# First node stage of a graph network: sent sums added on VectorE, x loaded feature-major, received sums stored in long runs

**Profile.** One profiled execution on the slowest core, in us unless ns is written; L12 is line 12 of the kernel. 1 busy time (PEld: TensorE's weight loads), 2 busy tenths in 40 slices (PEclk: granted clock), 3 DMA queues, 4 the chain that ended last, 5 costly groups with the idle time before them and its releaser, 6 DMA issues. The chain is left out here.

```text
span 4034.3 us, 87146 instructions
## 1 busy us (share of the span) xinstructions
PE 2603.3 (65%) x27690; PEld 2054.7 (51%) x27690; DVE 2768.8 (69%) x6543; ACT 1310.4 (32%) x2946; POOL 2817.7 (70%) x2423
## 2 busy tenths in 40 slices
PE   0677777777777674888866777775777776233232
PEld 0555555555555553666645555554555555233232
DVE  3455555555555555556648888886999998688887
ACT  0233333333333332544434444442333333111111
POOL 2477777777777774777767776765777775777775
PEclk9777777777777776999988887887888889565565
DMA  8566666666666665677743444444767775223322
GB/s 311 123 134 135 134 129 137 131 130 128 138 134 131 128 129 98 144 160 161 160 109 96 112 111 104 110 111 131 195 186 192 198 190 159 64 67 72 70 69 58
DMA packets 1022870, 532.46 MB, mean 132 GB/s; under 512 B 720786, under 2 KB 947549, under 8 KB 1021174
## 3 DMA queue, kind: packets, MB, share of 16 engines
q1 hardware_dynamic: 906728, 421.15, 40.8%
q0 software_dynamic: 111456, 83.89, 14.4%
q10 hardware_dynamic: 4622, 26.62, 1.6%
HBM read 318.17 MB, written 213.26 MB: 132 GB/s over the span
## 5 line engine op out<-in xcount | busy, mean ns | idle before, releaser
L2463 POOL DMA_INDIRECT sent_sum<-x_all,m_scat_idx x392 | 646.1, 1648 | 271.3 <-DMA sent_sum<-x_all,m_scat_idx 153.2
L3239 POOL DMA_INDIRECT f_h_rows<-h_t,f_index x441 | 491.1, 1114 | 193.6 <-issue 123.3
L2978 POOL DMA_INDIRECT f_rows<-y_t,f_index x441 | 451.7, 1024 | 164.0 <-issue 123.7
L3498 POOL DMA_INDIRECT f_rows<-z_t,f_index x441 | 441.0, 1000 | 167.3 <-issue 132.3
L2451 POOL DMA_INDIRECT x_all<-in_x,m_idx x392 | 429.5, 1096 | 176.3 <-issue 105.7
L534 PE MATMUL bank<-f_rows,f_S 128*128 128x64 bf16 x1127 | 179.2, 237 | 406.5 <-DVE f_third L2227 378.2
L534 PE MATMUL bank<-f_third,f_S 128*128 128x64 bf16 x3381 | 437.8, 217 | 0.0
L534 PE MATMUL bank<-f_rest,f_S 128*128 128x64 bf16 x3381 | 437.6, 218 | 0.0
L2774 DVE TENSOR_TENSOR x_all<-bank,m_r_parts 128x512 f32<-128x512 f32 x147 | 82.0, 558 | 482.8 <-ACT m_r_parts L2621 482.8
L534 PEld LDWEIGHTS bank<-f_third,f_S 128*128 128x128 bf16 x3381 | 373.3, 114 | 0.0
L534 PEld LDWEIGHTS bank<-f_rest,f_S 128*128 128x128 bf16 x3381 | 372.1, 114 | 0.5
(11 more groups left out here) (293 smaller groups left out, 7767.2 us busy)
## 6 DMA issues: line engine op xcount, KB each, us to landing
f_w_rows<-w_t SPq DMA_DIRECT2D x49, 576.0 KB, 4.7
sent_sum<-x_all ACTq DMA_DIRECT2D x12, 2096.0 KB, 31.7
m_src_row<-in_src_lin SPq DMA_DIRECT2D x49, 512.0 KB, 3.8
w_t<-x_all SPq DMA_DIRECT2D x49, 512.0 KB
f_own<-own_t SPq DMA_DIRECT2D x98, 256.0 KB
h_t<-f_h_out SPq DMA_DIRECT2D x98, 256.0 KB
z_t<-f_z_out SPq DMA_DIRECT2D x98, 256.0 KB
m_in_parts<-parts_t SPq DMA_DIRECT2D x49, 432.0 KB, 4.2
```

The costliest lines, as they stand in the source:

```text
L2463: pool.indirect_dma_start(sent_sum[k], bass.IndirectOffsetOnAxis(ap=scat_idx[e.h][:, t:t + 1], axis=0), rows_b[e.h][:, t, :], None, comput ...
L2978: pool.indirect_dma_start(in_rows[b.h][:, k, :], None, y1_t, bass.IndirectOffsetOnAxis(ap=sums.index[b.h][:, k:k + 1], axis=0)).then_inc(r ...
L3239: pool.indirect_dma_start(h24_rows[b.h][:, k, :], None, h24_t, bass.IndirectOffsetOnAxis(ap=sums.index[b.h][:, k:k + 1], axis=0)).then_inc ...
L3498: pool.indirect_dma_start(in_rows[b.h][:, k, :], None, z3_halves, bass.IndirectOffsetOnAxis(ap=sums.index[b.h][:, k:k + 1], axis=0)).then_ ...
```

**Old kernel.**

- median time of 3 runs: 4039.62 us
- profiled execution: 4036.46 us, span 4034.3 us
- busy share: PE, DVE, ACT, POOL: 65%, 69%, 32%, 70%
- mean granted TensorE clock: 0.795
- DMA packets: 1022870, 532.46 MB, mean 132 GB/s
- received sums stored (message stage), 49 times: from 199.6 to 1580.0 us
- received sums loaded (first node stage), 49 times: from 1590.0 to 2063.7 us

**Computes.**

```python
def _L0_gnn_ref(nodes, edges, senders, receivers, We1, be1, We2, be2, Wn1, bn1, Wn2, bn2):
    edge_in = jnp.concatenate([edges, nodes[senders], nodes[receivers]], axis=-1)
    e = jax.nn.relu(edge_in @ We1 + be1) @ We2 + be2
    sent_agg = jax.ops.segment_sum(e, senders, num_segments=N_NODES)
    recv_agg = jax.ops.segment_sum(e, receivers, num_segments=N_NODES)
    node_in = jnp.concatenate([nodes, sent_agg, recv_agg], axis=-1)
    n = jax.nn.relu(node_in @ Wn1 + bn1) @ Wn2 + bn2
    return nodes + n
...
x = _layernorm(x + _L0_gnn_ref(x, edge_attr_64, src, dst, ...), axis=-1)
x = _layernorm(x + _L1_gnn_ref(x, edge_index, edge_weight, L1_gnn_W, L1_gnn_b), axis=-1)
x = _layernorm(x + _L2_gnn_ref(x, edge_attr_16, ...), axis=-1)
x = _layernorm(x + _L3_gnn_ref(x, edge_weight, ...), axis=-1)
```

**Modification.**

- The message stage stores a group's received sums into a new table `received_t`, in which each partition's 8 rows of 64 lie next to each other (2 KB in one run), through `own_rows` and not `rows_of`.
- The first node stage loads the two sent tables' rows into separate tiles. VectorE adds them (`summed`) at the start of its step, one group ahead, and the sum and the received rows are transposed together: eight transposes and one copy a group.
- x is loaded as rows for the residual, and once more feature-major (64 partitions) from the input `x_T`, which goes straight into the hidden product with the first 64 rows of the weights. These two loads have semaphores of their own.

The diff:

```diff
--- before.py
+++ after.py
@@ -199,6 +199,7 @@
         z3_t = table("z3_t", 2 * D)
         f3_t = table("f3_t", D)
         own1_t, own3_t = [nc.dram_tensor(f"own{n}_t", (WIDE_GROUPS * P, WIDE * D), f32).ap() for n in (1, 3)]
+        received_t = nc.dram_tensor("received_t", (WIDE_GROUPS * P, WIDE * D), f32).ap()
         w5_t = table("w5_t", 2 * D, ROWS + WINDOW)
         parts_t = nc.dram_tensor("parts_t", (ROWS + WINDOW, 3 * D), bf16).ap()
         edge_dst_t = nc.dram_tensor("edge_dst_t", (WIDE_GROUPS, WIDE * P), bf16).ap()
@@ -1920,26 +1921,27 @@
         def first_node_stage():
             with ExitStack() as c:
                 s = c.enter_context(phase_semaphores(nc, "f0_", (
-                    "weights", "scaled", "safe", "root", "degrees", "deg_link", "loaded0", "loaded1", "transposed", "in_T", "hidden", "hidden_T",
+                    "weights", "scaled", "safe", "summed", "root", "degrees", "deg_link", "loaded0", "loaded1", "x_loaded0", "x_loaded1", "transposed", "in_T", "hidden", "hidden_T",
                     "out", "x1", "x1_psum", "x1_T", "tenth", "conv", "moved", "biased", "kept", "own", "centred", "square", "var", "std",
                     "link", "pool_link", "stored0", "stored1", "sp_passed")))
                 rows, numbers = wide_buffers(c, "f0_")
                 norm = Norm(rows, numbers)
                 loaded = [s[f"loaded{h}"] for h in range(2)]
                 stored = [s[f"stored{h}"] for h in range(2)]
-
-                inp, received = rows("in", 2 * D, 2), rows("received", 2 * D, 2)
+                x_loaded = [s[f"x_loaded{h}"] for h in range(2)]
+
+                inp, sent_1, received = rows("in", D, 2), rows("sent_1_", D, 2), rows("received", 2 * D, 2)
                 biased, x1, moved, own = rows("biased", D, 2), rows("x1_", D, 2), rows("moved", D, 2), rows("own", D, 2)
                 v, scaled, tenth = rows("v"), rows("scaled"), rows("tenth")
                 degree, safe = [c.enter_context(nc.sbuf_tensor(f"f0_{n}", [P, WIDE_GROUPS * WIDE], f32)) for n in ("degree", "safe")]
                 positive = c.enter_context(nc.sbuf_tensor("f0_positive", [P, WIDE_GROUPS * WIDE], f32))
-                inT = c.enter_context(nc.sbuf_tensor("f0_inT", [P, WIDE * P], f32))
+                xT = [c.enter_context(nc.sbuf_tensor(f"f0_xT{h}", [D, WIDE * P], f32)) for h in range(2)]
                 receivedT = c.enter_context(nc.sbuf_tensor("f0_receivedT", [P, WIDE * P], f32))
                 hidT = c.enter_context(nc.sbuf_tensor("f0_hidT", [HID, WIDE * P], f32))
                 x1T = c.enter_context(nc.sbuf_tensor("f0_x1T", [P, WIDE // 2 * P], f32))
                 Wpair = c.enter_context(nc.sbuf_tensor("f0_Wpair", [P, 2, D], f32))
                 b_conv = c.enter_context(nc.sbuf_tensor("f0_b_conv", [P, D], f32))
-                in_psum, received_psum, hid_psum, out_psum, pair_psum = wide_bank[0], wide_bank[1], wide_bank[2], bank[6], bank[7]
+                received_psum, hid_psum, out_psum, pair_psum = wide_bank[1], wide_bank[2], bank[6], bank[7]
                 block = c.enter_context(nc.Block())
 
                 @block.sync
@@ -1947,13 +1949,18 @@
                     def load(b):
                         if b.at(-2).exists:
 
-                            sp.wait_ge(s["biased"], b.g - 1)
                             sp.wait_ge(s["transposed"], b.g - 1)
                             sp.sem_inc(s["sp_passed"], 1)
-                        sp.dma_start(inp[b.h][:, :, 0:D], rows_of(io["x"], b.g)).then_inc(loaded[b.h], 16)
-                        sp.dma_start(inp[b.h][:, :, D:2 * D], rows_of(sent_sum[0], b.g)).then_inc(loaded[b.h], 16)
-                        sp.dma_start(received[b.h][:, :, 0:D], rows_of(sent_sum[1], b.g)).then_inc(loaded[b.h], 16)
-                        sp.dma_start(received[b.h][:, :, D:2 * D], rows_of(recv_sum, b.g)).then_inc(loaded[b.h], 16)
+                        sp.dma_start(received[b.h][:, :, 0:D], rows_of(sent_sum[0], b.g)).then_inc(loaded[b.h], 16)
+                        sp.dma_start(sent_1[b.h][:], rows_of(sent_sum[1], b.g)).then_inc(loaded[b.h], 16)
+                        sp.dma_start(received[b.h][:, :, D:2 * D], own_rows(received_t, b.g)).then_inc(loaded[b.h], 16)
+                        if b.at(-2).exists:
+
+                            sp.wait_ge(s["biased"], b.g - 1)
+                            sp.wait_ge(s["hidden"], b.g - 1)
+                            sp.sem_inc(s["sp_passed"], 1)
+                        sp.dma_start(inp[b.h][:], rows_of(io["x"], b.g)).then_inc(x_loaded[b.h], 16)
+                        sp.dma_start(xT[b.h][:], io["x_T"][:, bass.ds(b.g * (WIDE * P), WIDE * P)]).then_inc(x_loaded[b.h], 16)
 
                     def store(b):
                         sp.wait_ge(s["moved"], b.g + 1)
@@ -1982,21 +1989,21 @@
                         if b.at(-1).exists:
 
                             pe.wait_ge(s["in_T"], b.g)
-                        pe.wait_ge(loaded[b.h], b.round * 64 + 64)
+                        pe.wait_ge(s["summed"], b.g + 1)
                         pe.sem_inc(pe_passed, 1)
                         for t in range(WIDE):
-                            nc.tensor.transpose(in_psum[:, t * P:(t + 1) * P], inp[b.h][:, t, :], ident[:])
                             last = nc.tensor.transpose(received_psum[:, t * P:(t + 1) * P], received[b.h][:, t, :], ident[:])
                         last.then_inc(s["transposed"], 1)
 
                     def hidden(b):
                         if b.at(-1).exists:
                             pe.wait_ge(s["hidden_T"], b.g)
+                        pe.wait_ge(x_loaded[b.h], b.round * 32 + 32)
+                        pe.sem_inc(pe_passed, 1)
                         pe.wait_ge(s["in_T"], b.g + 1)
-                        pe.sem_inc(pe_passed, 1)
                         for half in range(2):
                             cols = slice(half * 4 * P, (half + 1) * 4 * P)
-                            nc.tensor.matmul(hid_psum[:, cols], Wn1a[:], inT[:, cols], start=True, stop=False)
+                            nc.tensor.matmul(hid_psum[:, cols], Wn1a[0:D, :], xT[b.h][:, cols], start=True, stop=False)
                             last = nc.tensor.matmul(hid_psum[:, cols], Wn1b[:], receivedT[:, cols], start=False, stop=True)
                         last.then_inc(s["hidden"], 1)
 
@@ -2053,7 +2060,6 @@
                         if b.at(-1).exists:
                             act.wait_ge(s["hidden"], b.g)
                         act.wait_ge(s["transposed"], b.g + 1)
-                        nc.scalar.activation(inT[:], in_psum[:], ACT.Copy)
                         nc.scalar.activation(receivedT[:], received_psum[:], ACT.Copy).then_inc(s["in_T"], 1)
 
                     def pairs_copied(b):
@@ -2099,9 +2105,9 @@
                         if b.at(-2).exists:
 
                             pool.wait_ge(s["centred"], b.g - 1)
-                        pool.wait_ge(loaded[b.h], b.round * 64 + 64)
+                        pool.wait_ge(x_loaded[b.h], b.round * 32 + 32)
                         pool.sem_inc(passed, 1)
-                        link(pool.tensor_scalar(biased[b.h][:], inp[b.h][:, :, 0:D], 2.0, None, ALU.mult))
+                        link(pool.tensor_scalar(biased[b.h][:], inp[b.h][:], 2.0, None, ALU.mult))
                         pool.tensor_tensor(biased[b.h][:], biased[b.h][:], bn2[:].unsqueeze(1).to_broadcast([P, WIDE, D]), ALU.add
                                            ).then_inc(s["biased"], 1)
 
@@ -2162,6 +2168,10 @@
                     links = Links(dve, s["link"], 2 * 5)
                     link = links.link
 
+                    def summed(b):
+                        dve.wait_ge(loaded[b.h], b.round * 48 + 48)
+                        nc.vector.tensor_tensor(received[b.h][:, :, 0:D], received[b.h][:, :, 0:D], sent_1[b.h][:], ALU.add).then_inc(s["summed"], 1)
+
                     def moved_rows(b):
 
                         dve.wait_ge(s["conv"], b.g + 1)
@@ -2173,6 +2183,10 @@
                                                 ).then_inc(s["moved"], 1)
 
                     def step(b):
+                        if b.k == 0 and b.fixed:
+                            summed(b)
+                        if b.at(1).exists:
+                            summed(b.at(1))
                         if b.exists:
                             dve.wait_ge(s["biased"], b.g + 1)
                             dve.wait_ge(s["out"], b.g + 1)
@@ -2420,7 +2434,7 @@
                         if g.exists:
                             sp.wait_ge(s["recv"], g.g * 2 + 2)
                             sp.sem_inc(s["sp_passed"], 1)
-                            sp.dma_start(rows_of(recv_sum, g.g), recv_out).then_inc(s["recv_stored"], 16)
+                            sp.dma_start(own_rows(received_t, g.g), recv_out).then_inc(s["recv_stored"], 16)
 
                     sp.dma_start(src_cols[:], io["src_tp"]).then_inc(s["cols_loaded"], 16)
                     turns(sp, step, drain=3)
```

**Predicted.** The prediction took the node stage's VectorE-TensorE loop to bound the changed kernel: 11.66 us a group, 1.8 over the period, +88 us over 49 groups, less 10 us in the message stage, for 4118 us, range 4075 to 4165.

**Effect.** The edit cost 4.4% of the run time.

The changed kernel takes 4229.24 us (median of 4 runs, 4213.97 to 4240.95) against 4043.36 us for the kernel before in the same runs: ratio 1.044, 95% interval 1.0405 to 1.0475, so about 186 us slower. Its profiled execution took 4213.97 us, with a span of 4209.0 us.

The account below looks back on a forecast made before the run.

Parts of the forecast that it names:

- the longer loop: Node stage: VectorE's add and eight transposes enter its loop with TensorE, 9.26 + 1.1 + 1.3 = 11.66 us a group.
- the clock: Node stage: TensorE's clock may fall as idle gaps grow, lengthening its loop part; only widened the range upwards, to 4165 us.
- the add: Node stage, VectorE: adding the sent rows costs 0.69 us like the centring or 1.36 like x1; about 1.3 expected.
- The added time: Node stage: the loop of 11.66 us is 1.8 more than the period, over 49 groups +88 us.
- two terms that had been put too high: Node stage loop: VectorE's step at 6.70 us, and the eight transposes, about 1.1 us with the handover.
- the message stage: Store of received sums: fewer, longer packets, but its engines wait mostly for each other; 10 us taken off.
- The strongest case against the forecast: Message stage: 12% of the packets lie wholly on its path, giving back about 105 us, near 4020 us; faster 0.07.

**Why the prediction was wrong: the longer loop was right, the clock was left out of the sum.**

**The main cause.** In each group VectorE forms v from the output product and normalises it to x1; TensorE then transposes x1 in four pairs. The new add stands in VectorE's order directly behind x1 of the group before, the transposes wait for it, and they stand in TensorE's order ahead of the pairs and the output product that VectorE's next step needs. So the add and eight transposes were inserted into the loop that sets the stage's pace. The longer turn made TensorE stand, about 3.1 us in 28 of the 49 groups, and much of what it did behind such a gap ran at half clock. The change cost 186 us, 4.4%. With the add, and its loads, moved one group ahead and nothing else changed, the kernel took 4052.83 us, ratio 1.0015 (0.9988 to 1.0042) to the kernel before: the order is the cause of the loss, not the work. With the order left as it was and the gap filled with useless transposes, it took 4111.01 us: about 118 of the 186 us are the clock.

**Right for the kernel after: what binds.** The prediction took the turn of VectorE (6.70 us from the start of v to the end of x1) and TensorE (2.56 us for pairs and output) as a loop of 9.26 us just below the period of 9.87, and said that add and transposes would enter it, for 11.66 us a group. With TensorE kept busy by useless transposes so that the clock was 1.00, the changed kernel had a period of 11.51 us and took 4111.01 us; the prediction had said 4118.

**Half right for the kernel before.** The prediction put the sixteen transposes outside the loop. In the trace that holds for every second group only: turns of 9.0 us (6.43 for VectorE, 2.57 for TensorE) change with turns of about 10.8 (6.70 and 4.1). In the longer ones TensorE waits about 1.7 us for a load, and the sixteen transposes, begun just before the end of x1 (1811.36), hold back the pairs until 1812.98 (kernel before; start us, us, engine, line, operation; in brackets the idle time before it and what ended that):

```profile
1811.20 0.30 PE L1988 MATMUL bank<-ident,f_in 128*128 128x128 f32 x1 [1.71 <-DMA f_received<-recv_sum]
...
1812.98 0.60 PE L2020 MATMUL bank<-ident,f_x 128*128 128x128 f32 x4
...
1815.42 0.69 DVE L2179 TENSOR_TENSOR f_v<-f_biased,bank 128x512 f32<-128x512 f32 x1 [4.06 <-PE bank L2010]
...
1824.41 0.69 DVE L2179 TENSOR_TENSOR f_v<-f_biased,bank 128x512 f32<-128x512 f32 x1 [2.57 <-PE bank L2010]
```

So 6.70 and 2.56 belong to different kinds of turn, and the period of 9.87 is the mean of two kinds. The added time was reckoned from the measured mean, so this did not move the forecast of the time before the change; but 6.70 was too high for the loop after it.

**Wrong: the clock.** This is the step that failed. The forecast kept 2.56 us for TensorE's part of the loop and let the clock only widen the range, up to 4165 us. In the changed kernel that part took 3.65 and 4.69 us in two groups next to each other, and the mean granted clock was 0.74 where it had been 1.00. The page before had the warning: there the message stage has TensorE busy 7 tenths and a clock of 7 tenths, and the node stage 8 tenths with 9 or more. TensorE had been busy for 8.6 us of a group and was to lose 1.0 of them, which leaves it standing for some 4 us of every turn of 11.66. Measured from the first start of v to the last, the stage took 652.0 us, 548.9 with the gap filled, and 471.5 before the change: 2.15 us a group are the clock and 1.61 the order at full clock. By the medians the clock is 118 us of the time (4229.24 to 4111.01).

**How the clock comes and goes.** In the 28 groups with such a gap, TensorE had run the hidden product at full clock (its eight matmuls in 4.3 us), was done early and stood 3.0 to 3.2 us before the transposes. Behind the gap the clock fell to half, at once or within the transposes and pairs, and this work is on the loop: in one turn (add ended at 1848.68), 1.49 us passed from the end of the add to the start of the pairs, where it was 0.94 with the gap filled, and pairs and output took 3.65 us, and 4.69 in the next turn, for 2.55. In about half of these groups the clock was back at 1.00 before the hidden product, and the gap came again. In the others, about every third group of the stage, it was not: the hidden product then took 8.1 us and left no gap, and the granted clock was back at 1.00 by the next group's output product. The Trainium skill, "TensorE: Matmul & The Clock Gate", section "HAM oscillation — how this bites in real kernels", describes the like for a kernel that waits for DMA: it idles, is throttled, and begins the next tile cold. This trace agrees, with a wait for VectorE (3.02 us) in place of DMA and 0.50 and 1.00 as the only levels that last.

**Too small: the add.** Expected at about 1.3 us, it took 1.75 (median of 49; 0.685 the fastest). GpSimd's add ran from 1846.65 to 1848.14, VectorE's began at 1846.94 and ended at 1848.68, about half a microsecond behind it; GpSimd's copy, from 1848.08, then took 1.07 us, and had taken 0.60 before. Each reads as one waiting for the other, not as both running slower. The Trainium skill, "SBUF — State Buffer", section "Who interferes with whom", says that a VectorE instruction with two SBUF inputs contends with a GpSimd instruction that reads SBUF, and that the ports they share are an exclusive lock; these rows agree. The 0.45 us was offset by two terms that had been put too high: the small mean instruction no longer met GpSimd's work (0.17 us, was up to 0.61), and VectorE's step shrank from 6.70 to 6.41 and 6.26 us; and the transposes took 0.94 us at full clock, not 1.1. That 11.51 us came so near to 11.66 is in part luck.

**Right in size by luck: the message stage.** 10 us were taken off, because packets fall but the engines there wait mostly for each other; the trace has 13.2 less. But the long runs put alone into the kernel before gave ratio 0.999 (0.9968 to 1.0013), and only 3 us in the trace's message stage, though they cut the packets of 600 to 1400 us from 194957 to 173173. Where the other 10 us of the changed kernel's trace come from is open. The strongest case against the forecast, that about 12% fewer packets (11% measured) give back 105 us, is excluded.

**What the removed work was worth.** Eight transposes (about 1.0 us) and a ScalarE copy of 1.0 us a group left engines that were not the bottleneck once the loop was longer. With the order repaired the transposes are never on the loop, and TensorE's part of a full-clock turn is always about 2.6 us, yet the stage did not become faster than before, 10.17 us a group against 9.87. VectorE's step meets GpSimd's work at another point (its mean instruction takes 1.0 us in the median group; before the change it took 0.17 in one kind of turn and 0.61 in the other), so that a full-clock turn takes 9.8 us, no less than the mean of 9.0 and 10.8. The rest is the clock: seven of 48 turns took 13.1 to 14.3 us at 0.56 to 0.62, 29 us more together than seven full-clock turns. What sets off these falls wasn't found.

**What to carry to other kernels.**

Before a new instruction is put into a software-pipelined engine's order, write down what stands ahead of it there and what on the other engine waits behind it: if both belong to the loop between the two engines, its whole duration is added to every turn, and doing it one group earlier can take it out again. When a change lets TensorE stand longer in each turn, price its part of the loop also at half clock; here the work right behind the gap ran slow, and that cost more than the lengthening itself. A trial with useless transposes in the gap told the clock's share in one run. Look also at single turns and not only at their mean: a period of 9.87 us was two kinds of turn, 9.0 and 10.8 us, with different limits.

**What the runs showed of the hardware.**

- More TensorE work made the kernel faster: 24 transposes a group more, in the idle gap, took it from 4229.24 to 4111.01 us, with the granted clock of the stage at 1.00 and not 0.74.
- TensorE's busy time says little without the clock: with the add moved ahead, the same 44 matmuls of a group kept it busy for 8.4 us of a turn at a granted clock of 1.00, and for 14.2 us of one at 0.57.
- A VectorE instruction of 8 numbers a partition takes 0.17 us alone and 1.02 to 1.07 us where it meets GpSimd's addition, with whose end its own coincides within 0.04 us. One that adds two SBUF tiles of 512 numbers a partition takes 0.69 us at its shortest and 1.75 us beside GpSimd's addition.
